# Two graph-attention layers over 8192 nodes: one program for both layers, layer 1 prepared inside layer 0, and a new numbering of the nodes

## The diff under test

The two layers become one block of instructions without meetings or flags in between; the flag is read once, at the end. Layer 1's statistics, normalising, turning and product with W1 are done for one group of 8 tiles at a time inside the next group of layer 0 (`finish_0` steps 5 to 8, `turn_z(1, ...)`, `products(1, ...)`), its h is kept in HBM (`h1_mid`) and read back when layer 0 ends; only the last group's part follows layer 0. In the opening the table of piece numbers is made for 8 tiles first and the loads start, x comes in 8 parts, statistics are judged by halves, two of the eight transposes of the first pass come early and five lie between the first weight tiles, and the first group's r is spread by a product with a diagonal and read from PSUM instead of through HBM. Nodes are numbered anew: a tile takes 32 neighbouring rows for each 32 partitions, from four stretches of 1024 rows in one half of the nodes (before: 2048 rows apart over all of them). Cut to its core:

```diff
+TURN_ORDER = [(0, 0), (0, 1), (1, 0), (1, 1), (0, 2), (1, 2), (0, 3), (1, 3)]
...
+        def quarters(ap, i):
+            c, t = divmod(i * TP, CT)
+            four = ap.rearrange("(c b t j) f -> c b j t f", c=COLS, b=BK, j=BP)
+            return [(slice(b * BP, (b + 1) * BP), four[c, b, :, t:t + TP, :]) for b in range(BK)]
...
+        def r_of(g):
+            r = r_ps if g == 0 else r_row[:, g * GW:(g + 1) * GW]
...
+            def indices(c, t0, t1):
+                for b in range(BK):
+                    q = slice(b * BP, (b + 1) * BP)
+                    tt = slice((c * CT + t0) * BK * COLS, (c * CT + t1) * BK * COLS)
+                    step(nc.gpsimd.iota(piece_rows[q, tt].rearrange("p (t a c) -> p t a c", a=BK, c=COLS),
+                                        pattern=[[BP * (N // LC), t1 - t0], [N // LC * LC, BK], [BK, COLS]],
+                                        base=b + (c * CT * P + t0 * BP) * (N // LC), channel_multiplier=N // LC))
+
+            nc.gpsimd.memset(ident[:], 0.0).then_inc(ident_made, 1)
+            pool.wait_ge(ident_made, 1)
+            nc.gpsimd.affine_select(out=ident[:], in_=ident[:], compare_op=ALU.not_equal, fill=1.0,
+                                    base=0, pattern=[[-1, P]], channel_multiplier=1).then_inc(ident_made, 1)
+            pool.wait_ge(ident_made, 2)
+            indices(0, 0, G)
+            for n in range(len(PASSES) * PIECES):
+                load_piece(pool, n)
+                if n == PIECES:
+                    indices(0, G, CT)
+                    indices(1, 0, CT)
+
...
+            load_weights(0, W0, a0)
+            for i in range(XP):
+                for q, block in quarters(x, i):
+                    sp.dma_start(x_all[q, part_of(0, i), :], block).then_inc(x_loaded[i], 16)
+                if i == 3:
+                    load_weights(1, W1, a1)
+            for i in range(XP):
+                sp.wait_ge(h_kept[0], 2 * (i + 1))
+                sp.dma_start(eight_of(h_mid, i), h_all[:, part_of(0, i), 0:F]).then_inc(h_stored, 16)
+            store_block(0)
...
+            for i in range(NG - 1):
+                sp.dma_start(h_all[:, part_of(1, i), 0:F], h1_mid[i].rearrange("p (t f) -> p t f", f=F))\
+                    .then_inc(h1_loaded, 16)
+            for i in range(ER):
...
+            def keep_zT(i):
+                act.wait_ge(z_turned[1], i + 1)
+                nc.scalar.activation(yy, zT_ps(1, i), ACT.Relu, accum_out=z_sums[:, i:i + 1])\
+                    .then_inc(zT_ready[1], 1)
+
+            def keep_h(i):
+                if i < NG - 1:
+                    act.wait_ge(x_stored, 16 * (i + 1))
+                for half in range(2):
+                    act.wait_ge(h_done[1], 2 * i + half + 1)
+                    ps = h_ps(1, i, half)
+                    nc.scalar.activation(sd_next[:, half_of(i, half), :], ps[:, :, F:F + 3], ACT.Identity)\
+                        .then_inc(sd_kept, 1)
+                    into = tiles(ye)[:, half * TP // 2:(half + 1) * TP // 2, :] if i < NG - 1 \
...
+            act.wait_ge(set_up, 1)
+            for i in range(PIECES):
+                if i == 2:
+                    deviation(0, 0, slice(0, T // 2))
+                if i == 9:
+                    deviation(0, 1, slice(T // 2, T))
+                if i == 28:
+                    exps(0)
+                mask_piece(act, i)
+            for s in range(1, NG * COLS + 1):
+                for i in range(PIECES):
+                    if s % COLS == 0 and s >= 4 and i == 18:
+                        deviation(1, s // COLS - 2, part_of(1, s // COLS - 2))
+                    if s % COLS == 0 and s >= 4 and i == 29:
+                        keep_zT(s // COLS - 2)
+                    mask_piece(act, s * PIECES + i)
+                    if s % COLS == 0 and s >= 4 and i == PIECES - 1:
+                        keep_h(s // COLS - 2)
+                    if s % COLS == 1 and s >= 3 and i == BK * BK:
+                        elu((s - 3) // COLS)
+            elu(NG - 1)
+            deviation(1, NG - 1, part_of(1, NG - 1))
+            keep_zT(NG - 1)
+            keep_h(NG - 1)
+            exps(1)
...
+            def turn_z(layer, i):
+                z = x_all[:, part_of(0, i), :] if layer == 0 else tiles(xr)
+                pe.wait_ge(z_ready[layer], i + 1)
+                if layer == 0 and i >= 2:
+                    pe.wait_ge(zT_ready[0], i - 1)
+                for t in range(TP):
+                    last = nc.tensor.transpose(zT_ps(layer, i)[:, t * P:(t + 1) * P], z[:, t, :], ident[:])
+                last.then_inc(z_turned[layer], 1)
+
+            def products(layer, i):
+                zT = zTs[i % 2] if layer == 0 else yy
+                pe.wait_ge(zT_ready[layer], i + 1)
+                for half in range(2):
+                    if layer == 0 and i >= 1:
+                        pe.wait_ge(h_kept[0], 2 * i - 1 + half)
+                    for t in range(TP // 2):
+                        b = half * TP // 2 + t
+                        last = nc.tensor.matmul(h_ps(layer, i, half)[:, t, :], zT[:, b * P:(b + 1) * P],
+                                                W_exts[layer][:, 0:HZ], start=True, stop=True)
...
+                pe.wait_ge(diag_ready, layer + 1)
+                for i in range(2):
+                    c = slice(i * 512, (i + 1) * 512)
+                    last = nc.tensor.matmul(r_ps[:, c], ones[:], r_diag[:, c], start=True, stop=True)
+                last.then_inc(r_spread, 1)
...
+                        pe.wait_ge(acc_read, layer * NG + g - 1)
+                        pe.wait_ge(h_kept[1], 2 * (g - 1) if layer == 0 else 2 * NG)
+                    if g == 0 and j % (T // FOLDS) == 0:
...
+                        if g >= 1 and j == 49:
+                            turn_z(1, g - 1)
+                        if g >= 1 and j == 53:
+                            products(1, g - 1)
+                    elif g == 0 and j == 8:
...
+            for i in range(XP):
+                if i + 1 < XP:
+                    turn_z(0, i + 1)
+                products(0, i)
+            spread(0)
+            for g in range(NG):
+                sum_tiles(0, g)
+            turn_z(1, NG - 1)
+            products(1, NG - 1)
+            spread(1)
+            for g in range(NG):
+                sum_tiles(1, g)
...
+                nc.vector.tensor_tensor(r_diag.rearrange("p (t m) -> p t m", m=P),
+                                        ident[:].rearrange("p (o m) -> p o m", o=1).to_broadcast([P, G, P]),
+                                        r_col[:, 0:G].rearrange("p (t o) -> p t o", o=1).to_broadcast([P, G, P]),
+                                        ALU.mult).then_inc(diag_ready, 1)
...
+                    nc.vector.tensor_tensor(ye, ye, xr, ALU.add).then_inc(out_ready, 1)
+                elif step == 5:
+                    dve.wait_ge(out_ready, g + 1)
+                    link(statistics(tiles(ye), g))
+                    variance(1, part_of(1, g))
+                elif step == 6:
+                    inverse(1, g, part_of(1, g))
+                elif step == 7:
+                    normalise(1, g, tiles(ye), tiles(xr), 0, TP // 2)
+                else:
+                    normalise(1, g, tiles(ye), tiles(xr), TP // 2, TP)
...
+            finish_at = {5: 0, 7: 1, 9: 2, 34: 3, 36: 4, 37: 5, 44: 6, 45: 7, 46: 8}
...
+            keep_WT(0)
+            for i in range(XP // 2):
+                last = first_statistics(i)
+            link(last)
+            variance(0, slice(0, T // 2))
+            link(first_statistics(4))
+            inverse(0, 0, slice(0, T // 2))
+            normalise(0, 0, x_part(0), x_part(0))
+            normalise(0, 1, x_part(1), x_part(1))
+            keep_zT(0)
+            keep_WT(1)
+            first_statistics(5)
+            normalise(0, 2, x_part(2), x_part(2))
+            keep_h(0)
+            keep_zT(1)
+            first_statistics(6)
+            normalise(0, 3, x_part(3), x_part(3))
+            keep_h(1)
+            keep_zT(2)
+            link(first_statistics(7))
+            variance(0, slice(T // 2, T))
+            keep_h(2)
+            keep_zT(3)
+            inverse(0, 1, slice(T // 2, T))
+            normalise(0, 4, x_part(4), x_part(4))
+            keep_h(3)
...
+            for h, s in TURN_ORDER[0:2]:
+                turn_edges(dve, 0, h, s)
+            keep_h(6)
+            keep_zT(7)
+            keep_h(7)
+            extreme_values(0)
+            diagonals(0)
+            dve.wait_ge(exps_ready, 1)
+            dve.wait_ge(h_stored, 16 * XP)
+            fold(0, 0)
+            turn_edges(dve, 0, *TURN_ORDER[2])
+            dve.wait_ge(r_spread, 1)
...
-        constants()
-        for layer, x_in, W_in, a_in, x_to in ((0, x, W0, a0, x_mid), (1, x_mid, W1, a1, out)):
-            prepare(layer, x_in, W_in, a_in)
-            run_paths(layer, fast_path_0(x_in, x_to) if layer == 0 else fast_path_1(x_in, x_to),
```

(250 more changed lines are left out.)

1137 lines of the change are left out of this document (529 added, 608 removed).

## What the kernel has to compute

```python
h = relu(layernorm(x))                       # layer 0
h = h @ W0
e = leaky_relu(h @ a_src + (h @ a_dst)[None, :], 0.2)
valid = (adj > 0) & (h.sum(1) != 0)
att = softmax(where(valid, e, -1e9)); att = where(valid, att, 0)
att = where(att >= 1e-4, att, 0) * valid.sum(1)
x = x + elu(h + att @ h)
h = relu(layernorm(x)) @ W1                  # layer 1
e = leaky_relu(h @ a1_src + (h @ a1_dst)[None, :], 0.2)
x = x + softmax(where(adj > 0, e, -9e15)) @ h
```

## Baseline

| | |
|---|---|
| median of 3 runs | 2094.59 us (2093.0 to 2095.05) |
| time of the profiled execution | 2092.04 us |
| span of its profile | 2090.2 us |
| granted TensorE clock, mean | 0.966 of full speed |
| busy share | PE 92%, DVE 83%, ACT 69%, POOL 58% |
| DMA | 565.00 MB, mean 270 GB/s over the span |

### Its profile

One profiled execution on the slowest core, in us unless ns is written; L12 is line 12 of the kernel. 1 busy time (PEld: TensorE's weight loads), 2 busy tenths in 40 slices (PEclk: granted clock), 3 DMA queues, 4 the chain that ended last, 5 costly groups with the idle time before them and its releaser, 6 DMA issues. The chain is left out here.

```text
span 2090.2 us, 39108 instructions
## 1 busy us (share of the span) xinstructions
PE 1922.6 (92%) x16852; PEld 1911.3 (91%) x16852; DVE 1734.5 (83%) x1989; ACT 1445.8 (69%) x1661; POOL 1210.6 (58%) x971
## 2 busy tenths in 40 slices
PE   0568999999999999999945999999999999999997
PEld 0568999999999999999945999999999999999997
DVE  4567898889899898888837789898988989898985
ACT  2957898888888888888004448777777777787710
POOL 3436777776767766765000437767767676777600
PEclk9688999999999999999977899999999999999998
DMA  7899989897989989897112968898988888998910
GB/s 201 256 342 361 337 303 324 295 338 269 328 294 315 320 284 326 286 330 255 31 49 57 399 226 308 275 316 290 304 302 293 312 293 315 307 321 279 314 46 12
DMA packets 204539, 565.00 MB, mean 270 GB/s; under 512 B 18880, under 2 KB 76608, under 8 KB 202048
## 3 DMA queue, kind: packets, MB, share of 16 engines
q0 software_dynamic: 138240, 503.38, 69.5%
q1 hardware_dynamic: 66112, 58.99, 9.2%
HBM read 541.20 MB, written 21.10 MB: 269 GB/s over the span
## 5 line engine op out<-in xcount | busy, mean ns | idle before, releaser
L916 PE MATMUL psum<-h_all,arena 128*128 128x129 f32 x16384 | 1845.4, 276 | 29.7 <-DVE arena L909 29.7
L916 PEld LDWEIGHTS psum<-h_all,arena 128*128 128x128 f32 x16384 | 1841.8, 193 | 32.1 <-issue 25.2
L199 POOL DMA_INDIRECT arena<-in_adj_dram,piece_rows x960 | 1201.5, 1252 | 777.1 <-ACT arena L209 442.7
L209 ACT ACTIVATE arena<-arena,half_step 128x1024 uint8<-128x1024 int32 x960 | 1343.2, 1442 | 360.9 <-DMA arena<-in_adj_dram,piece_rows 233.9
L909 DVE SCALAR_TENSOR_TENSOR arena<-arena,rho_col 128x1024 f32<-128x1024 f32 x1024 | 1287.0, 1278 | 223.2 <-PE psum L916 210.6
L225 DVE STREAM_TRANSPOSE arena<-arena 128x1024 f32<-128x1024 f32 x240 | 296.2, 1236 | 26.9 <-ACT arena L209 26.9
L209 ACT ACTIVATION_READ_ACCUMULATOR arena<-arena,half_step 128x1 f32 x512 | 91.3, 178 | 0.0
L992 ACT ACTIVATE arena<-arena 128x1024 f32<-128x1024 f32 x8 | 8.5, 1057 | 103.7 <-DVE arena L1048 103.6
L523 PE MATMUL psum<-ident,arena 128*128 128x128 f32 x128 | 26.5, 345 | 53.7 <-DVE arena L405 53.7
L523 PEld LDWEIGHTS psum<-ident,arena 128*128 128x128 f32 x128 | 20.7, 183 | 55.0 <-DVE arena L405 54.3
L531 PE MATMUL psum<-arena 128*128 128x131 f32 x256 | 47.0, 341 | 24.1 <-ACT arena L500 24.1
(11 more groups left out here) (99 smaller groups left out, 183.4 us busy)
## 6 DMA issues: line engine op xcount, KB each, us to landing
arena<-in_adj_dram,piece_rows POOLq DMA_INDIRECT x960, 6.7
edgesT<-arena SPq DMA_DIRECT2D x8, 1024.0 KB, 9.4
arena<-edgesT SPq DMA_DIRECT2D x8, 1024.0 KB, 11.2
arena<-r_mid SPq DMA_DIRECT2D x2, 3072.0 KB, 24.3
arena<-in_x_dram SPq DMA_DIRECT2D x16, 256.0 KB, 8.2
h_mid<-h_all SPq DMA_DIRECT2D x16, 256.0 KB, 5.7
arena<-h_mid SPq DMA_DIRECT2D x8, 512.0 KB, 21.6
arena<-in_x_dram SPq DMA_DIRECT2D x32, 128.0 KB, 15.4
```

Source lines behind the costliest of these rows:

```text
L199: pool.indirect_dma_start(adj_in[n % NA], None, adj_pieces, bass.IndirectOffsetOnAxis(ap=piece_rows[:, column:column + 1], axis=0))\
L209: nc.scalar.activation(pack_bytes[h][:, k, a], adj_in[n % NA], ACT.Sigmoid, bias=half_step[:, 0:1], scale=STEEP, accum_out=counted).then_i ...
L916: last = nc.tensor.matmul(acc_tile(g, k), wT[:, k * P:(k + 1) * P], h_all[:, j, :], start=(j == 0 and k % 2 == 0), stop=(j == T - 1), skip ...
```

## Timing with the edit

Run time went down by 2.6%.

The changed kernel takes 2038.64 us (median; 2037.42 to 2040.73) against 2093.8 us for the kernel before, run beside it: a ratio of 0.9737, 95% interval 0.9725 to 0.9749. Its profiled execution took 2040.73 us.

What follows compares the result with a forecast made beforehand. TensorE was taken to bound both layers once weights flow, with time to win before and between them. Gains 51 + 28 less 23 and 4 give 52 us, from 2094.6 to 2043 us, range 2008 to 2075; faster 0.88.

Steps and rivals of the forecast that it cites:

- the opening: Before layer 0's first products: loads no longer wait for the whole table, first products near 100 us, a gain of 28.
- the pause: TensorE between the layers: only the last group's part stays, 36 us in all instead of 86.9, a gain of 51.
- The price: In layer 0: TensorE turns and multiplies seven groups between its sums, 3.3 us a group, a loss of 23 us.
- new stalls on queues in order: In layer 0's groups: VectorE gets about 6 us and ScalarE about 7 us more a group; 4 us allowed.
- the strongest way to a slower kernel: ScalarE late with turned tiles, TensorE waits some 12 us in seven groups, opening load-bound: near 2105 us; slower 0.09.
- the stall behind them: TensorE's stop after the first products of layer 0, 5.39 us before: stays or grows, no term in the sum.
- The prediction's reason: Opening of layer 0: the next pass is no readier than before, so the stall of 5.39 us stays or grows.
- the wait of 9.70 us for r: Between the layers: this wait goes, leaving 11 us for extremes, exponentials and the spread of r.

## Review

### Why the prediction was right, and where its terms were off

The main cause of the gain is the pause of TensorE between the two layers: it shrank from 86.9 to 32.1 us, and layer 0 paid 18.6 us for the work that moved into it, so that 36 of the 51 us by which the span fell come from there. The larger net part of these 36 needed no moving of work: with the preparation still behind layer 0, but in one block of instructions without meetings, flag and a reading of x behind them, the pause is 24 us shorter; moving the preparation into layer 0 gave 13 net. About 10 more come from the opening, by the traces (no run undid it), the rest from a faster first group.

- The prediction put the pause at 36 us, a gain of 51: 8.9 us to finish the last group, 10 for statistics, root and normalising, 6 for turning and product, 11 for extremes, exponentials and the spread of r. It is 32.1, a gain of 54.7: 8.9, 6.2, 7.3 and 9.7. The prediction took it as one term; experiments part it. With layer 1 prepared behind layer 0 in one block the pause is 62.9 us and the kernel takes 2051.97 us; with three meetings of all engines, a flag and the reading back of all of x behind them put in as well, 77.5 us and 2063.69. So the place of the preparation gives 30.8 us of pause for 18.0 us of longer layer 0, net 13 us, and leaving out meetings, flag and the late reading back gives 14.6 us of pause without moving any work. The last 9.4 us to the pause of before were not isolated. In its trace 18.8 us lie between the finish of layer 0 and the first statistics, where the kernel with the meetings put in has 10.7; 3.3 of the difference lie between the last step on the flag and the next load, where the flag is read and a branch taken (5.2 us for 1.9). The Trainium skill (Runtime: NRT & Kernel Launch, Instruction fetch mechanics) says that a taken branch out of the fetched window waits for a fetch; no run here shows it.
- The price was put at 3.3 us a group, 23 us; it is 2.66, 18.6 us. The estimate took busy times, which overlap, where starts should be compared: turns 0.87 us, products 1.79. The trace of the kernel before had the right figure: 1.33 us from start to start for four tiles, twice that for a group.
- For new stalls on queues in order 4 us were allowed, and the strongest way to a slower kernel was ScalarE late with each group's turned tile, 12 us a group. It did not come: in all seven groups TensorE's turns and products have no idle time before them, and the groups follow each other every 117.9 us, the 115.25 of before and 2.65 more.
- The term that was mis-sized is the opening: 28 us were booked. The first products came at 104.63, 23.4 us earlier, near the 100 expected; but the stall behind them, of which the prediction said only that it "stays or grows" and booked nothing, grew from 5.39 to 19.86 us, and 9.7 us remained (11.3 to 12.5 in three other traces with the same opening). The second pass was ready by its own supply. In the changed kernel ScalarE waited 21.1 us for late transposes; with these moved ahead of the first weights it waited for loads instead (28.8 us for 16.3) and the time was 2038.25, unchanged. The prediction's reason, that the next pass is no readier than before, is not right as it stands: it began at the same time (122.87 us for 123.45) and was ready 9.65 us sooner, with 11.2 MB moved in that stretch instead of 14.9, both at a full DMA share. That the bytes are the cause is read from the traces; no run shows it by itself.
- That the total came within 5 us of the 2043 foretold is in part luck: the opening's missing 18 us were made up by the pause (3.7), the price (4.4), the 4 us of stalls that did not come, and 5.2 us from groups that ran faster, 4.6 of them in the first. Behind the stall, runs of 160 and 304 products took 20.18 and 34.56 us for 20.95 and 36.90, and the stop between them 1.80 for 3.25. The granted clock was 0.89 for 0.86 in the first run and 1.00 for 0.92 in the second (1.00 is 2.4 GHz throughout, the others are means over this and 1.2 GHz). Part of it is chance: with the old numbering, and a stop of 1.88 us, the second run took 35.86 us at 0.95.
- The new numbering and the spread of r over the diagonal hardly show: with the old numbering 2041.47 us, with layer 1's first r through HBM 2041.56, and a pause 2.2 us longer; both intervals overlap the changed kernel's, whose time is 2038.64 us. The prediction counted the wait of 9.70 us for r as gone; the product with the diagonal takes back most of it.

### What to carry to other kernels

Where a stage's supply comes from its own chain of loads, starting the consumer earlier mostly moves its wait (here 9.7 of 23.4 us remained): follow the lead to the first place where the consumer meets the next delivery, and book what is left there. Preparation between two stages that the first engine idles through can be done in pieces inside the first stage, at the price of its own issue time; but a good part of such a pause may be meetings, flags and data read back only behind them (here 24 us of 54.7), and goes without moving any work. Take prices from start to start of instructions, not from busy times.

### What the runs showed of the hardware

Moving bytes was the limit early in layer 0. The stretch from ScalarE's start on the second pass to the first transpose of that pass, in three kernels:

| kernel | from, to (us) | moved | pieces of adj | stores and other loads | mean | DMA share |
|---|---|---|---|---|---|---|
| before | 123.4 to 162.0 | 14.88 MB | 6.51 MB | 8.34 MB | 385 GB/s | 0.99 |
| changed | 122.8 to 152.4 | 11.18 MB | 6.77 MB | 4.40 MB | 378 GB/s | 1.01 |
| changed, all transposes ahead of the weights | 106.6 to 147.1 | 15.31 MB | 6.76 MB | 8.52 MB | 378 GB/s | 0.98 |

The stretch is as long as its bytes take at about 380 GB/s, and what differs is the traffic beside the pieces: in the first and the third the spread load of r (3.5 MB) and three stores of edge bytes (1 MB each) are issued in it, in the changed kernel one such store. No run left that traffic out. With the first pass's transposes ahead of the first weights, between 125 and 155 us (columns: length; busy us and instructions of TensorE, its weight loads, VectorE, ScalarE, GpSimd; granted clock, DMA share, GB/s):

```profile
125.00:155.00 30.00, 20.64 (x163) 20.47 (x162) 14.87 (x13) 15.27 (x21) 8.62 (x10) 0.83 1.01 382
```

All 16 DMA engines are busy throughout at 382 GB/s, and ScalarE, which masks what they bring, works half of the time. The Trainium skill (DMA: Bandwidth & Descriptors, Specifications) gives 435 GB/s as the ceiling of the fabric; with this mixture of rows of 4 KB, stores and spread loads the mean of these 30 us stays below it at a full share.

A change of ScalarE's table costs 1.29 us here, from the start of the load to the next instruction, as the timeline of the changed kernel shows between the layers:

```profile
1074.65 1.06 ACT L523 ACTIVATE arena<-arena 128x1024 f32<-128x1024 f32 x1 [20.10 <-DVE arena L816]
1075.73 1.28 ACT L525 ACT_TABLE_LOAD   x1
1077.02 1.06 ACT L525 ACTIVATE arena<-arena 128x1024 f32<-128x1024 f32 x1
```

The Trainium skill (ScalarE: Activation LUTs, What ACT_TABLE_LOAD costs) gives 1283 ns for the load, which agrees, and about 1380 ns of draining beside it, which this trace does not show. The change has 39 loads for 27; TensorE shows no idle time at layer 1's turns and products inside the groups.

Pieces landed sooner with the new numbers (median 5.8 us for 6.6 with the old ones in the same kernel), which the time did not show.
